# ScalarE multiplies the edge vectors by the components of the direction in two attention loops

### What is the reference?

```python
y0, y1 = rsh[:, 0], rsh[:, 1:4]
m1_s, m1_v = _cg_tp(msg_s, msg_v, y0, y1, w1[:, :CS], ...)   # scalars, dots, scaled vectors, cross products
a = sum(leaky(m1_s @ W_alpha) * alpha_dot)                   # logits; softmax over the edges of a node
val_v = einsum('ecx,cd->edx', m1_v, Wv_val) * sigmoid(val_s @ Wg)[..., None]
m2_s, m2_v = _cg_tp(sigmoid(val_s), val_v, y0, y1, w2_ss, ...)
agg = segment_sum(alpha * linear(m2_s, m2_v), dst)
```

```python
o0a = w1 * ms
o0b = w4 * (einsum('eud,ed->eu', mv, Y1) / SQ3)
o1a = (w2 * ms)[:, :, None] * Y1[:, None, :]
o1b = w3[:, :, None] * mv
o1c = w5[:, :, None] * (cross(mv, Y1[:, None, :]) / SQ2)
```

### Which lines change?

ScalarE gets a stage `vectors` in both loops, and `values_by_y` in L0: six activations each, which write the unweighted vectors times each direction component. VectorE takes differences and sums of these and weighs them afterwards; in L0 it first multiplies the whole message by y0. The 576-wide and the dot multiplications of `product` go. All later stages run one step later, so that a stage of ScalarE fits in ahead of `tensor`; the scatter in L0 keeps its count by `each=6` in `steps`.

```diff
-        prod = k.sb("prod", [128, 2, PW])
-        t1 = k.sb("dot_terms", [128, 2, 3, CV])
-        t2 = k.sb("cross_terms", [128, 2, 3, FV])
         ten = [k.sb(f"tensor_product{n}", [128, 2, MW]) for n in range(2 if first else 1)]
+        by_y = [k.sb(f"vectors_by_y{n}", [128, 2, 3, FV]) for n in range(2)]
+        val_y = k.sb("values_by_y", [128, 2, 3, FV]) if first else None
+        by_y0 = k.sb("message_by_y0", [128, 2, FN]) if first else None
+        raw_b = k.sb("scalars_for_vectors", [128, 2, CS])
+        crossed = k.sb("crossed", [128, 2, FV])
+        dotted = k.sb("dotted", [128, 2, CV])
+        dotted2 = k.sb("dotted_values", [128, 2, CV]) if first else None
...
-        S1 = 13
-        S2 = 14 if first else 3
+        S1 = 12 if first else 11
+        S2 = 12 if first else 3
...
-                for stage, lag in ((gather, 0), (add_target, 1), (split, 3)):
+                for stage, lag in ((gather, 0), (add_target, 1), (split, 4)):
...
             if first:
-                order = ((turn_second, 4), (front, 1), (maxima, 4), (turn_first, 2), (values, 4),
-                         (edge_weights, 1), (dense, 2), (fetch, 4), (turn_logits, 3), (total, 5))
+                order = ((turn_second, 5), (front, 2), (maxima, 5), (turn_first, 3), (values, 5),
+                         (edge_weights, 2), (dense, 3), (fetch, 5), (turn_logits, 4), (total, 6))
             else:
-                order = ((front, 1), (turn_first, 2), (maxima, 4), (more_maxima, 4),
-                         (edge_weights, 1), (dense, 2), (fetch, 4), (turn_logits, 3), (total, 5))
+                order = ((front, 2), (turn_first, 3), (maxima, 5), (more_maxima, 5),
+                         (edge_weights, 2), (dense, 3), (fetch, 5), (turn_logits, 4), (total, 6))
 
...
+            def by_component(out, vectors, y, s, counter, size=CV):
+
+                for u in range(2):
+                    for i in range(3):
+                        last = act.activation(out(u, i), vectors(u), ACT.Copy, scale=rows[s][:, u, y + i:y + i + 1])
+                last.then_inc(counter, 1)
+
+            R_V = R_Y + 1 if first else R_U3
+
+            def vectors(at):
+                g, s, r = at
+                act.wait_ge(whole[s], r * 32 + 32)
+                if past(g, 2):
+                    act.wait_ge(tensored, (g - 1) * S1)
+                by_component(lambda u, i: by_y[g % 2][:, u, i, :], lambda u: msg[s][:, u, CS:FN], R_V, s, turned_by_y)
+
+            def values_by_y(at):
+                g, s, r = at
+                act.wait_ge(logited, g * S2 + 2)
+                by_component(lambda u, i: val_y[:, u, i, :], lambda u: vv[:, u, :], R_V, s, values_turned)
+
             if first:
-                order = ((exps, 5), (evac_second, 4), (exp_correction, 5), (evac_first, 2),
-                         (front, 1), (rows_of_logits, 3), (squash, 2))
+                order = ((exps, 6), (evac_second, 5), (exp_correction, 6), (evac_first, 3),
+                         (front, 2), (values_by_y, 4), (rows_of_logits, 4), (squash, 3), (vectors, 2))
             else:
-                order = ((exps, 5), (exp_correction, 5), (evac_first, 2), (front, 1),
-                         (rows_of_logits, 3), (squash, 2))
+                order = ((exps, 6), (exp_correction, 6), (evac_first, 3), (front, 2),
+                         (rows_of_logits, 4), (squash, 3), (vectors, 2))
 
...
-            def product(a, b, cvec, dvec, xvec, y0, y, m, sem, base):
...
-                add(dve.tensor_tensor(t1[:], dvec, y4.to_broadcast([128, 2, 3, CV]), ALU.mult))
-                dot_at = at[0]
-                add(dve.tensor_tensor(t2[:], xvec.unsqueeze(2).to_broadcast([128, 2, 3, FV]),
-                                      y4.to_broadcast([128, 2, 3, FV]), ALU.mult))
-                cross_at = at[0]
...
+            def cross(of, out, add):
+
                 for i in range(3):
                     q, z = (i + 1) % 3, (i + 2) % 3
+                    add(dve.tensor_tensor(out(i), of[:, :, z, CV * q:CV * q + CV],
+                                          of[:, :, q, CV * z:CV * z + CV], ALU.subtract))
 
             def tensor(at):
 
                 g, s, r = at
+                n = [g * S1]
+
+                def add(ins):
+                    ins.then_inc(tensored, 1)
+                    n[0] += 1
+
+                m, v = ten[0], by_y[g % 2]
+                vec = m[:, :, 128:512].rearrange("p u (i q) -> p u i q", i=3)
+                ws = p_w[:, :, 0:128].rearrange("p u (t n) -> p u t n", t=2)
+                wv = p_w[:, :, 128:WN].rearrange("p u (t n) -> p u t n", t=3)
+                y0, y = rows[s][:, :, R_Y:R_Y + 1], rows[s][:, :, R_Y + 1:R_Y + 4]
+                sc, fv = msg[s][:, :, 0:CS], msg[s][:, :, CS:FN]
                 dve.wait_ge(whole[s], r * 32 + 32)
                 dve.wait_ge(weighed, g + 1)
                 if past(g, 1):
                     dve.wait_ge(turned1, g)
                 if first:
+                    add(dve.tensor_tensor(by_y0[:], msg[s][:], y0.to_broadcast([128, 2, FN]), ALU.mult))
+                    add(dve.tensor_tensor(raw_b[:], ws[:, :, 1, :], sc, ALU.mult))
+                    dve.wait_ge(tensored, g * S1 + 1)
+                    sc, fv = by_y0[:, :, 0:CS], by_y0[:, :, CS:FN]
+                    add(dve.tensor_tensor(m[:, :, 0:64], ws[:, :, 0, :], sc, ALU.mult))
                 else:
+                    add(dve.tensor_tensor(m[:, :, 0:64], ws[:, :, 0, :], sc, ALU.mult))
+                    add(dve.tensor_tensor(raw_b[:], ws[:, :, 1, :], sc, ALU.mult))
+                add(dve.tensor_tensor(vec[:, :, :, 64:96], wv[:, :, 0:1, :].to_broadcast([128, 2, 3, CV]),
+                                      fv.rearrange("p u (i n) -> p u i n", i=3), ALU.mult))
+                if not first:
+                    y = rows[s][:, :, R_U3:R_U3 + 3]
+                dve.wait_ge(tensored, g * S1 + 2)
+                add(dve.tensor_tensor(vec[:, :, :, 0:64], raw_b[:].unsqueeze(2).to_broadcast([128, 2, 3, 64]),
+                                      y.unsqueeze(3).to_broadcast([128, 2, 3, 64]), ALU.mult))
+                dve.wait_ge(turned_by_y, g + 1)
+                cross(v, lambda i: crossed[:, :, CV * i:CV * i + CV], add)
+                add(dve.tensor_tensor(dotted[:], v[:, :, 0, 0:CV], v[:, :, 1, CV:2 * CV], ALU.add))
+                dve.wait_ge(tensored, n[0])
+                add(dve.tensor_tensor(dotted[:], dotted[:], v[:, :, 2, 2 * CV:3 * CV], ALU.add))
+                add(dve.tensor_tensor(vec[:, :, :, 96:128], wv[:, :, 2:3, :].to_broadcast([128, 2, 3, CV]),
+                                      crossed[:].rearrange("p u (i n) -> p u i n", i=3), ALU.mult))
+                dve.wait_ge(tensored, n[0] - 1)
+                add(dve.tensor_tensor(m[:, :, 64:96], wv[:, :, 1, :], dotted[:], ALU.mult))
...
             def second_product(at):
                 g, s, r = at
-                base = g * S2
-                dve.wait_ge(logited, base + 2)
+
+                def add(ins):
+                    ins.then_inc(logited, 1)
+
+                m, base = ten[1], g * S2
+                vec = m[:, :, 128:512].rearrange("p u (i q) -> p u i q", i=3)
+                y0, y = rows[s][:, :, R_Y:R_Y + 1], rows[s][:, :, R_Y + 1:R_Y + 4]
                 if past(g, 1):
                     dve.wait_ge(turned2, g)
-                y0, y = factors(s)
-                v4 = vv[:].rearrange("p u (i n) -> p u i n", i=3)
-                product(gates[:, :, 0:64], gates[:, :, 0:64], v4, v4, vv[:], y0, y, ten[1],
-                        logited, base + 4)
+                add(dve.tensor_tensor(m[:, :, 0:64], gates[:, :, 0:64], y0.to_broadcast([128, 2, 64]), ALU.mult))
+                add(dve.tensor_tensor(vec[:, :, :, 0:64],
+                                      gates[:, :, 0:64].unsqueeze(2).to_broadcast([128, 2, 3, 64]),
+                                      y.unsqueeze(3).to_broadcast([128, 2, 3, 64]), ALU.mult))
+                dve.wait_ge(logited, base + 2)
+                add(dve.tensor_tensor(vec[:, :, :, 64:96], vv[:].rearrange("p u (i n) -> p u i n", i=3),
+                                      y0.unsqueeze(3).to_broadcast([128, 2, 3, CV]), ALU.mult))
+                dve.wait_ge(values_turned, g + 1)
+                add(dve.tensor_tensor(dotted2[:], val_y[:, :, 0, 0:CV], val_y[:, :, 1, CV:2 * CV], ALU.add))
+                cross(val_y, lambda i: vec[:, :, i, 96:128], add)
+                dve.wait_ge(logited, base + 8)
+                add(dve.tensor_tensor(m[:, :, 64:96], dotted2[:], val_y[:, :, 2, 2 * CV:3 * CV], ALU.add))
...
-                for stage, lag in ((tensor, 2), (locate, 6), (argue, 5), (add, 6), (logits, 3), (weight, 5),
-                                   (maxima, 4), (second_product, 3), (one_hot, 0)):
+                for stage, lag in ((tensor, 3), (locate, 7), (argue, 6), (add, 7), (logits, 4), (weight, 6),
+                                   (maxima, 5), (second_product, 4), (one_hot, 1)):
...
```

(37 more changed lines are left out.)

### What did one profiled run look like?

The page is one execution under the profiler, slowest core; times in us unless marked ns, Lnnn a source line. Parts: engine busy times, 40 slices in busy tenths (PEclk is TensorE's granted clock), DMA queues, the critical chain, the costliest instruction groups (busy, mean ns, idle before and its releaser), DMA issues. The chain is left out here.

```text
span 9072.8 us, 155495 instructions
## 1 busy us (share of the span) xinstructions
PE 7137.0 (79%) x41668; PEld 6060.5 (67%) x41668; DVE 6597.4 (73%) x25901; ACT 3523.9 (39%) x10585; POOL 5692.5 (63%) x6658
## 2 busy tenths in 40 slices
PE   0304888888888888999989998688777777777776
PEld 0203777777777776777767777578766666666665
DVE  4404888888899995555566665466689999999983
ACT  0001333333333333555556665488722222222222
POOL 6877888888865552777647775244466666666650
PEclk9999999999999996999989998555588888888885
DMA  5332223222222221222212222122222222222220
GB/s 209 79 63 51 51 51 52 52 51 51 52 43 38 37 36 26 55 55 55 51 41 60 60 60 42 34 49 49 50 50 48 48 49 49 49 49 49 48 38 9
DMA packets 685117, 473.77 MB, mean 52 GB/s; under 512 B 312707, under 2 KB 641592, under 8 KB 684003
## 3 DMA queue, kind: packets, MB, share of 16 engines
q0 software_dynamic: 256000, 249.17, 15.5%
q1 hardware_dynamic: 418178, 188.98, 8.9%
q10 hardware_dynamic: 10078, 25.68, 0.8%
HBM read 364.19 MB, written 97.24 MB: 51 GB/s over the span
## 5 line engine op out<-in xcount | busy, mean ns | idle before, releaser
L1277 POOL DMA_INDIRECT l_edges_message<-target_table,l_edges_rows x880 | 1519.1, 1726 | 267.9 <-issue 267.6
L817 PE MATMUL l_edges_sums<-l_edges_prod,l_edges_hot 128*125 128x192 f32 (+1 forms) x7040 | 1172.9, 320 | 8.0 <-DVE l_edges_prod L876 7.8
L1267 POOL DMA_INDIRECT l_edges_message<-message_table,l_edges_rows x880 | 883.4, 1004 | 348.1 <-issue 329.8
L817 PEld LDWEIGHTS l_edges_sums<-l_edges_prod,l_edges_hot 128*125 128x125 f32 x7040 | 1088.0, 188 | 10.2 <-issue 9.6
L1524 ACT ACTIVATE l_edges_logits_turned<-l_edges_head_logits 12x256 bf16<-12x256 f32 (+1 forms) x440 | 164.2, 373 | 2368.0 <-PE l_edges_head_logits L1379 2368.0
L730 POOL DMA_INDIRECT l_edges_message<-message_table,l_edges_rows x880 | 870.3, 989 | 253.3 <-issue 214.7
L779 ACT ACTIVATE l_edges_hot<-l_edges_hot,l_edges_rows 128x125 f32<-128x125 f32 x3080 | 936.7, 390 | 4.9 <-POOL l_edges_hot L742 4.9
L1342 PE MATMUL l_edges_turned<-k_consts,l_edges_tensor_product 128*128 128x128 f32 x5280 | 729.9, 284 | 249.7 <-ACT l_edges_tensor_turned L1494 182.5
L1366 PE MATMUL l_edges_dense<-l_edges_dense_v,l_edges_tensor_turned 128*128 128x128 f32 x5280 | 909.7, 318 | 0.0
L1366 PEld LDWEIGHTS l_edges_dense<-l_edges_dense_v,l_edges_tensor_turned 128*128 128x128 f32 x5280 | 827.7, 227 | 64.8 <-issue 61.7
L1342 PEld LDWEIGHTS l_edges_turned<-k_consts,l_edges_tensor_product 128*128 128x128 f32 x5280 | 614.2, 145 | 305.4 <-issue 229.6
(11 more groups left out here) (369 smaller groups left out, 18112.4 us busy)
## 6 DMA issues: line engine op xcount, KB each, us to landing
l_edges_rows<-rows_by_dst SPq DMA_DIRECT2D x660, 90.0 KB, 2.2
l_edges_message<-message_table,l_edges_rows POOLq DMA_INDIRECT x1760, 2.6
rows_by_dst<-front_pad_d SPq DMA_DIRECT2D x20, 990.0 KB, 17.8
l_radial_rows<-rows_by_dst SPq DMA_DIRECT2D x220, 90.0 KB
place_row_buffer<-in_edge_rows_dram SPq DMA_DIRECT2D x50, 328.1 KB
rows_by_src<-front_pad_s ACTq DMA_DIRECT2D x20, 759.0 KB, 12.5
l_edges_rows<-rows_by_src SPq DMA_DIRECT2D x220, 69.0 KB
l_edges_message<-target_table,l_edges_rows POOLq DMA_INDIRECT x880, 3.7
```

Of the source, the lines that this page charges most:

```text
L817: last = pe.matmul(out[0:PB, bank, col:col + n], hot[b][:, u, y, :], m, start=u == 0, stop=u == 1, skip_group_check=True)
L1267: pool.indirect_dma_start(out=msg[s][:, u, :], out_offset=None, in_=k.table, in_offset=bass.IndirectOffsetOnAxis(ap=rows[s][:, u, R_SRC:R_ ...
L1277: pool.indirect_dma_start(out=msg[s][:, u, :], out_offset=None, in_=k.table_dst, in_offset=bass.IndirectOffsetOnAxis(ap=rows[s][:, u, R_DS ...
```

### How long did it take before?

| | before |
|---|---|
| time, median of 3 | 9074.39 us |
| profiled execution: its own time | 9074.86 us |
| profiled execution: span | 9072.8 us |
| mean granted TensorE clock | 0.86 of full |
| TensorE matmul busy | 7137.0 us (79%) |
| VectorE busy | 6597.4 us (73%) |
| GpSimd busy | 5692.5 us (63%) |
| ScalarE busy | 3523.9 us (39%) |

### Did it help?

The edit cost 15.1% of the run time.

The kernel after takes 10440.8 us (median of 4 runs, 10439.62 to 10443.93) against 9072.56 us for the kernel before (median of 4 runs, 9068.62 to 9083.95), a ratio of 1.1506 with a 95% interval of 1.1486 to 1.1526: 1368 us slower.

What follows compares the result with a forecast made beforehand. The prediction took VectorE to bound most of both loops, with GpSimd holding L0's first part. Savings of 15, 90 and 150 us, less some 20 us of filling, gave 235 us less: 8840 us, range 8720 to 8980 us.

Steps and rivals of the forecast that it cites:

- What bounds the loops: VectorE bounds most of L0 and L3, busy 185.92 and 182.31 of 200 us; GpSimd holds L0's first 150 groups.
- What is freed on VectorE: In each product, about 0.9 us of 1.1 us is freed: 1.8 us a group in L0, 0.9 us in L3.
- What ScalarE gets: Six activations of 96 columns for each product, at most 2.3 us, or 4.7 us a group in L0.
- It has room: ScalarE in L0, busy 73.01 us in 200, can take the activations; it waits 79.8 us for turned logits.
- The way to end slower that was named: New activations delay evacuations for TensorE, or `vectors` blocks ScalarE until gathers land: 0.4 us a step, 9250 us; slower 0.09.
- The later lags: One more step of filling, costing some 20 us over the two loops.
- the three terms: Savings: 15 us in L0's first 150 groups, 90 us in its other 70, 150 us in L3's 220.

### Why was the prediction wrong?

It forecast 8840 us, 235 us less than before; the kernel took 10440.8 us, 1368 us more. The main cause is the place of the new stage `vectors`, the six activations on gathered vectors, in ScalarE's order: it stands behind the wait for TensorE's turned logits. With that stage moved ahead of the wait, and nothing else changed, the kernel took 8829.6 us.

- **What bounds the loops.** It took VectorE as the bound of most of both loops, and GpSimd as near its limit in the first 150 groups of L0. For L0 this held: with the stage moved, the second part got 89 us shorter, 90 us were foreseen, and the first 150 groups take 11.6 us each, as they do with the later lags alone on the kernel before, so that there the work taken off VectorE won nothing. In L3 about 0.9 us a group was taken off VectorE and only 0.36 us won, so there VectorE was not the only bound. The times of a group that it started from, 12.1, 11.4 and 10.5 us, are 12.0, 11.6 and 10.2 us by the whole loops; nothing hangs on that.
- **What is freed on VectorE.** About 0.9 us was foreseen for each product; the profile after has 615 us less over 660 products, 0.93 us.
- **What ScalarE gets.** At most 2.3 us for six activations was foreseen from a row of 390 ns; one takes 358 ns, six together 1.68 us, since neighbours overlap. The Trainium skill, in ScalarE: Activation LUTs, section What ACT_TABLE_LOAD costs, gives 186 ns and 0.833 ns per element for one such instruction, 93 ns more for one pointer operand (here the direction component), and 93 ns of overlap between neighbours; by that an instruction of 96 columns would be an estimated 359 ns. The trace agrees, with 358 ns and with 1.68 us for six.
- **The step that failed: "It has room".** The prediction took ScalarE's idle time, 79.8 us in a window of 200 us waiting for the turned logits alone, as room for the new work. An engine that runs its list in order can use such a wait only for stages that stand ahead of it. The new stage stood behind it, so that VectorE got its operands only after the end of TensorE's step, while TensorE's next step needed VectorE's product. VectorE waited 3.5 us a group in L0 and 4.6 us in L3, and a group went from 12.0 us in the first part of L0, 11.6 in its second and 10.2 in L3 to 14.3, 14.7 and 13.8 us. By the traces the two loops together last 1356 us longer, nearly all of the measured loss. One step of lag looks like room between the two stages, but the end of ScalarE's step falls into the middle of VectorE's next one.
- **What the waits set off on TensorE.** The prediction had no term for TensorE's clock, and a part of the loss comes by way of it. The same 41,668 matmuls were busy for 7699.0 us after the change against 7137.0 us before and 7025.5 us with the stage moved. In L3, TensorE's part of the ring, from the start of its turn to the end of the logits' turn, took 10.1 us a group on average after the change and 8.9 us with the stage moved, at a mean granted clock of 0.73 against 0.84 (times over 1200 us of each loop, clocks from 7500 to 8400 us); the rest of the ring took 3.85 us against 1.0 us. So of 4.0 us a group between these two kernels about 1.2 us passed in TensorE's part and 2.8 us in the work of ScalarE and VectorE that nothing covered.
- **The way to end slower that was named.** It had the new stage delaying the evacuations that TensorE waits for, or blocked until a gather lands, for 9250 us. The direction was right, the wait was another: ScalarE waited for gathers 13.1 us in the whole run, TensorE's wait for evacuations in 2900 to 3100 us stayed at 14.7 us against 14.1 us, and the victim was VectorE's product. Its price, 0.4 us a step, was far too small: the loops lost 1356 / 440 = 3.1 us a step.
- **It isn't the amount of work.** With the stage ahead of the wait and its activations done twice, the kernel took 8883.9 us, 54 us more than with them once. With one wide activation of 0.76 us in place of six (which leaves out that each product has its own factor), but last in the order, it took 10071.3 us.
- **The later lags.** They were priced at 20 us of filling. Alone, on the kernel before, they took 59 us off, to 9015.5 us, all in the first part of L0.
- **The size of the gain, once the wait is avoided.** 8829.6 us is near the forecast, but in part by luck, since two of the three terms are off: the first part of L0 gets 74 us shorter (foreseen 15), nearly all of it by the lags; the second 89 us (foreseen 90); L3 80 us (foreseen 150). In L3 another wait shows up: VectorE's argument of the exponential waits for ScalarE's turned logits, 18.1 us over 20 groups, against 3.0 us before. That this wait is what kept L3 from the full gain fits in size but was not tried. The wait in 7500 to 7700 us, before and then with the stage moved:

```profile
DVE l_edges_exp_arg L1761 <- ACT l_edges_logits_turned L1524: 3.0, 3, 1.2
```

```profile
DVE l_edges_exp_arg L1757 <- ACT l_edges_logits_turned L1516: 18.1, 12, 2.3
```

The Trainium skill, in Perfetto Trace Analysis, section Identifying the Most-Contended Engine, advises to find the engine with the highest occupancy and to optimize it first. In most of both loops that was VectorE (179.64 to 185.92 us of 200 in three windows), its occupancy did fall, and the time rose by 15%. The next section of Perfetto Trace Analysis in the Trainium skill, Optimization Strategy, on finding an engine's gaps and the semaphores that end them, is the one that this case needed, and for the engine that receives the work.

### What carries over to other kernels?

When work moves to an engine with idle time, look up where in its order the idle time lies and what ends it: new work belongs ahead of the wait that makes the room. Behind that wait it is late for any consumer that the wait itself, by way of other engines, depends on in the next step, as here. How work behind the wait fares with a consumer outside the ring was not tried. A lag of one step between two in-order engines is worth only what lies between the end of the one's stage and the start of the other's, so read it from a timeline with both engines. A ring of such waits showed here as no engine near full, at most 77% busy (TensorE) and 60 to 63% (VectorE, the busiest before), with a wait in every group on each of TensorE, VectorE and ScalarE.

### What did the runs show of the hardware that was not expected?

- TensorE's clock differed between kernels with the same matmuls in L3, and not always as one would guess. The granted clock (a mean of the two levels, 1.2 and 2.4 GHz) was 0.83 before, 0.72 after, 0.85 with the stage moved, and 0.63 with one wide activation in place of six behind the wait, where TensorE waited less for the product than with six (29.1 us over 15 groups against 39.8 us over 14; before the change 3.9 us over 20). The Trainium skill, in TensorE: Matmul & The Clock Gate, section What's actually happening, says that the clock is throttled by default and that activity releases it; that the clock was lower where TensorE waited longer agrees between before (0.83) and after (0.72), and the 0.63 does not fit so simply. In single steps, the granted clock stood at 1.00 while TensorE waited for the product, in both kernels with the stage behind the wait. After the longer wait, 2.87 us with six activations, the eight matmuls of the turn still ran at 1.00 and took 1.09 us, and the clock fell to 0.50 behind them. After the shorter wait, 1.94 us with one activation, the clock was at 0.52 from the turn's start on, and the same eight took 1.93 us. Why it fell earlier there is open; what it cost is not: the rest of the ring got 0.92 us shorter, TensorE's part 0.65 us longer, and L3 gained only 0.3 us a group.
- GpSimd's small instructions aren't of fixed length. In the first part of L0 (1000 to 2200 us) the four that split the logits took 1822 ns together in the kernel before and 1414 ns with all later stages one step later, with the same operands; where GpSimd is nearly always occupied, this 0.41 us is the size of most of the 0.45 us a group that the lags won. The traces show what VectorE does beside them. Of the last three of the four, 37 began during VectorE's 576-wide multiplication in the kernel before, and each took 0.60 to 0.62 us. With the later lags none did; 189 began during the weighing at the head of the product, and each took 0.19 to 0.20 us. So with the later lags these instructions fall beside another part of VectorE's step; why that part and not another stretches them is open, and it was not tried alone.
